# Edge stage of a graph network: gathered rows added by VectorE, destinations' rows as three bf16 parts

## The diff under test

DVE adds the gathered rows (`rows`) and PE's two banks into `act[GATHERED]`; ACT's ReLU then works in place on that buffer, and the identity product goes. The ring of rows is freed by this join (`s_joined`), no longer by PE. The destinations' table is kept as three bf16 parts whose sum is the fp32 value, `hot_t` is bf16, and PE makes three bf16 products for each tile in place of one fp32 product. The parts are made by ACT and DVE in turn at the end of the stage before; the source table and `u0` move to places of their own.

```diff
@@ end_out (ACT, stage before)
-                a.activation(a3.pq[0:B, blocks(e), :, :], out, ACT.Copy).then_inc(s_src, n)
-                a.activation(a3.u0[:, ENDS[e][0] * B:(ENDS[e][-1] + 1) * B], ps[:, KV, 0:n * B], ACT.Copy).then_inc(s_u0, 1)
+                a.activation(src[:, blocks(e), :], out[:, :, 0, :], ACT.Copy).then_inc(s_src, n)
+                a.activation(a3.u0[:, ENDS[e][0] * B:(ENDS[e][-1] + 1) * B], ps[:, KV, 0:n * B], ACT.Copy)
+                a.activation(a3.q_parts[:, blocks(e), 0, :], out[:, :, 1, :], ACT.Copy).then_inc(s_q[0], 1)
+                a.wait_ge(s_ql, e + 1)
+                for j, at in zip(ENDS[e], places(e)):
+                    last = a.activation(a3.q_parts[:, j, 1, :], a3.q_left[:, at, :], ACT.Copy)
+                last.then_inc(s_q[1], 1)
@@ DVE, stage before
+            def end_left(e):
+                n = len(ENDS[e])
+                out = ps[0:B, PR, 0:n * 2 * D].rearrange("p (a w k) -> p a w k", w=2, k=D)
+                v.wait_ge(s_q[0], e + 1)
+                if ENDS[e][-1] >= 4:
+                    v.wait_ge(s_q[2], ENDS[e][-1] - 3)
+                for i, (j, at) in enumerate(zip(ENDS[e], places(e))):
+                    last = v.tensor_tensor(a3.q_left[:, at, :], out[:, i, 1, :], a3.q_parts[:, j, 0, :], ALU.subtract)
+                last.then_inc(s_ql, 1)
+                v.wait_ge(s_q[1], e + 1)
+                for j, at in zip(ENDS[e], places(e)):
+                    v.tensor_tensor(a3.q_parts[:, j, 2, :], a3.q_left[:, at, :], a3.q_parts[:, j, 1, :],
+                                    ALU.subtract).then_inc(s_q[2], 1)
@@ edge stage
-        hot_t = [ph.sb(f"hot_t{s}", [B, W]) for s in range(2)]
+        hot_t = [ph.sb(f"hot_t{s}", [B, W], BF16) for s in range(2)]
@@ POOL, before the gathers of round r
                 if r >= AHEAD:
-                    pool.wait_ge(s_pre[GATHERED], r - AHEAD + 2)
+                    pool.wait_ge(s_joined, r - AHEAD + 1)
@@ DVE
+            def join(r):
+                here = v.snap(r & (AHEAD - 1), min_val=0, max_val=AHEAD - 1)
+                v.wait_ge(s_pre[GATHERED], r + 2)
+                v.wait_ge(s_rows, r * (16 * GT) + 16 * GT)
+                v.tensor_tensor(act[GATHERED].rearrange("p t k -> p (t k)"),
+                                ps[:, 2 * GATHERED:2 * GATHERED + 2, :].rearrange("p b k -> p (b k)"),
+                                rows[:, bass.ds(here, 1), :, :].rearrange("p o a k -> p (o a k)"),
+                                ALU.add).then_inc(s_joined, 1)
+
-            def turned(r, s, wide):
+            def turned(r, s, wide, joined=None):
                 load_range(v, regs, r, s)
                 if wide or s != GATHERED:
                     v.wait_ge(s_src[s], r * 16 + (16 if s != GATHERED else 16 - 16 * ROUNDS))
                     v.tensor_scalar(hot_s[s][0:B, :], src_row[s][:], lane[0:B, :], None, ALU.is_equal).then_inc(s_hot_s[s], 1)
+                if joined is not None:
+                    join(joined)
@@ DVE, round_of
                 if not last:
-                    turned(r + 1, 0, wide)
+                    turned(r + 1, 0, wide, None if wide else r)
@@ PE, inputs
                 else:
-                    for i in range(GT):
-                        pe.matmul(place(s, i), ea_row[:, i * 128:(i + 1) * 128], a3.w_parts[:], start=i % 4 == 0, stop=False,
-                                  skip_group_check=True)
+                    for i in range(GT - 1):
+                        edge_value(i)
                 with pe.Fori(lo, end) as d:
                     n = used[s].next()
                     pe.wait_ge(s_hot_t[s], n)
                     for i in range(GT):
-                        last = pe.matmul(place(s, i), hot_t[s][:, i * 128:(i + 1) * 128],
-                                         a3.pq[0:B, bass.ds(d, 1), 1, :].rearrange("p a k -> p (a k)"),
-                                         start=False, stop=False, skip_group_check=True)
+                        for p in range(3):
+                            last = pe.matmul(place(s, i), hot_t[s][:, i * 128:(i + 1) * 128],
+                                             a3.q_parts[:, bass.ds(d, 1), p, :].rearrange("p a k -> p (a k)"),
+                                             start=False, stop=False, skip_group_check=True)
                     last.then_inc(s_free[s], 1)
                 if sorted_group:
                     last = source(GT - 1)
                 else:
-                    here = pe.snap(r & (AHEAD - 1), min_val=0, max_val=AHEAD - 1)
-                    pe.wait_ge(s_rows, r * (16 * GT) + 16 * GT)
-                    for k in range(2):
-                        last = pe.matmul(ps[:, 2 * s + k, :], g.ident[:],
-                                         rows[:, bass.ds(here, 1), 4 * k:4 * k + 4, :].rearrange("p o a k -> p (o a k)"),
-                                         start=False, stop=True, skip_group_check=True)
+                    last = edge_value(GT - 1)
                 last.then_inc(s_pre[s], 1)
@@ ACT
+            with a.Fori(0, ROUNDS) as r:
+                taken(r, 0)
+                a.wait_ge(s_joined, a.snap(r + 1))
+                a.activation(act[GATHERED], act[GATHERED], ACT.Relu).then_inc(s_act[GATHERED], 1)
```

More of the change, by code:

```diff
@@ L1884, in orders_phase @@
         h_ring = a3.h_ring
-        src = a3.pq[0:B, :, 0, :]
+        src = a3.src[0:B]
         diag = h_f[:, RING * W:RING * W + 4 * B].rearrange("p (a k) -> p a k", k=B)
@@ L1903, in orders_phase @@
         s_src = ph.sem("src")
-        s_u0 = ph.sem("u0")
+        s_q = [ph.sem(f"q{i}") for i in range(3)]
+        s_ql = ph.sem("ql")
         s_out = ph.sem("out")
@@ L2103, in end @@
                 if e:
-                    pe.wait_ge(s_u0, e)
+                    pe.wait_ge(s_ql, e)
+                    pe.wait_ge(s_q[0], e)
                 else:
@@ L2303, in _ @@
                 pool.dma_start(a3.w_parts[3 * i:3 * i + 3, :], g.bias_rows[:, BIAS_EDGE:BIAS_EDGE + D]).then_inc(s_w, 16)
-            pool.dma_start(a3.pq[B:B + 1, :, 0, :],
+            pool.dma_start(a3.src[B:B + 1, :, :],
                            io["mw1"][2 * D:2 * D + 1, :].unsqueeze(1).to_broadcast([1, NB, D])).then_inc(s_w, 16)
@@ L2450, in end_norm @@
                 v.tensor_tensor(mr[:, at], nm[:, at], r[:, at], ALU.mult).then_inc(s_r, 1)
+            def end_left(e):
[11 more added lines that the diff above has]
+                                    ALU.subtract).then_inc(s_q[2], 1)
             sums(0)
             row_out(0)
-            for s in range(NS):
+            for s in range(max(end_at) + 1):
+                if s >= NS:
+                    if s in end_at:
+                        end_left(end_at[s])
+                    continue
                 sk, c = SLOT_OF[s]
@@ L2525, in edge_phase @@
         s_act = [ph.sem(f"act{s}") for s in range(2)]
+        s_joined = ph.sem("joined")
         s_hot = ph.sem("hot")
@@ L2753, in source, with edge_value @@
                     return pe.matmul(place(s, i), hot_s[s][:, i * 128:(i + 1) * 128],
-                                     a3.pq[0:B + 1, bass.ds(at[i], 1), 0, :].rearrange("p a k -> p (a k)"),
+                                     a3.src[0:B + 1, bass.ds(at[i], 1), :].rearrange("p a k -> p (a k)"),
                                      start=i % 4 == 0, stop=False, skip_group_check=True)
+                def edge_value(i):
+                    return pe.matmul(place(s, i), ea_row[:, i * 128:(i + 1) * 128], a3.w_parts[:], start=i % 4 == 0,
+                                     stop=False, skip_group_check=True)
                 if sorted_group:
@@ L2824, in _, with taken @@
             more = a.value_load(g.rounds[0:1, 0:1], min_val=1, max_val=MORE)
-            with a.Fori(0, a.snap(more + ROUNDS)) as r:
+            def taken(r, s):
+                a.wait_ge(s_pre[s], a.snap(r + 2))
+                a.activation(act[s], ps[:, 2 * s:2 * s + 2, :].rearrange("p b (t k) -> p (b t) k", k=D),
+                             ACT.Relu).then_inc(s_act[s], 1)
+            with a.Fori(0, ROUNDS) as r:
+                taken(r, 0)
+                a.wait_ge(s_joined, a.snap(r + 1))
+                a.activation(act[GATHERED], act[GATHERED], ACT.Relu).then_inc(s_act[GATHERED], 1)
+            with a.Fori(ROUNDS, a.snap(more + ROUNDS)) as r:
                 for s in range(2):
-                    a.wait_ge(s_pre[s], a.snap(r + 2))
-                    a.activation(act[s], ps[:, 2 * s:2 * s + 2, :].rearrange("p b (t k) -> p (b t) k", k=D),
-                                 ACT.Relu).then_inc(s_act[s], 1)
+                    taken(r, s)
 def update_phase(nc, g, a3, out):
@@ L2923, in attention_and_messages @@
         store = sb_messages("m_store", [128, NB * 3 * WIDE + 1], BF16)
-        room = store[:, 0:2 * (NB * 2 * D + N)].bitcast(F32)
-        a3.pq = room[:, 0:NB * 2 * D].rearrange("p (b w k) -> p b w k", w=2, k=D)
-        a3.u0 = room[:, NB * 2 * D:NB * 2 * D + N]
```

(4 more changed lines are left out.)

## The computation

```python
def _L3_gnn_ref(h, edge_index, edge_attr, msg_w1, msg_b1, msg_w2, msg_b2, ...):
    src, dst = (edge_index[0], edge_index[1])
    m_in = jnp.concatenate([h[src], h[dst], edge_attr], axis=1)
    msg = jax.nn.relu(m_in @ msg_w1 + msg_b1) @ msg_w2 + msg_b2
    agg = jax.ops.segment_sum(msg, dst, num_segments=h.shape[0])
    ...
```

## Where the time went without the edit

| what | value |
|---|---|
| profiled execution, device time | 3566.42 us |
| its span | 3564.7 us |
| PE busy | 3252.6 us (91%) |
| PE weight loads busy | 2529.9 us (71%) |
| DVE busy | 1620.1 us (45%) |
| ACT busy | 1241.9 us (35%) |
| POOL busy | 898.7 us (25%) |
| granted TensorE clock, mean of the span | 0.971 |
| DMA over the span | 103 GB/s |

### One profiled run, no edit

How to read it: one execution, slowest core, us unless ns; L and a number is a source line. 1 busy time by engine, 2 the same in 40 slices (tenths; PEclk the granted TensorE clock), 3 DMA queues, 4 the chain that set the end, 5 groups by cost and what they waited for, 6 DMA issues and landing times. The chain is left out here.

```text
span 3564.7 us, 82525 instructions
## 1 busy us (share of the span) xinstructions
PE 3252.6 (91%) x23698; PEld 2529.9 (71%) x23699; DVE 1620.1 (45%) x4433; ACT 1241.9 (35%) x3761; POOL 898.7 (25%) x938
## 2 busy tenths in 40 slices
PE   5988998989989989999789999999995999998988
PEld 3656666667764444444489999999884888888887
DVE  7977778889974320000544211111223443444444
ACT  6766777777751220000433222111332111111111
POOL 2000000000020000000067777000225656655550
PEclk8999999999999999999689999999997999999999
DMA  3012222333349378978044333222333434433431
GB/s 85 18 36 71 71 71 89 107 108 116 117 131 233 83 180 193 232 186 192 12 108 126 90 81 81 72 80 72 112 88 93 97 93 95 93 91 89 91 85 65
DMA packets 115781, 368.35 MB, mean 103 GB/s; under 512 B 37613, under 2 KB 54481, under 8 KB 102712
## 3 DMA queue, kind: packets, MB, share of 16 engines
q1 hardware_dynamic: 86647, 334.12, 34.0%
q0 software_dynamic: 25696, 29.21, 5.5%
q10 hardware_dynamic: 3154, 1.60, 0.2%
HBM read 278.22 MB, written 86.61 MB: 102 GB/s over the span
## 5 line engine op out<-in xcount | busy, mean ns | idle before, releaser
L2618 POOL DMA_INDIRECT edge_rows<-src_table,src_idx x432 | 460.5, 1066 | 307.0 <-DMA edge_rows<-src_table,src_idx 172.2
L2288 POOL DMA_INDIRECT slots<-lane,src_idx x352 | 342.1, 972 | 107.6 <-issue 107.6
L2828 ACT ACTIVATE edge_work<-edge_ps 128x1024 f32<-128x1024 f32 x114 | 116.7, 1023 | 702.7 <-PE edge_ps L2783 416.9
L1422 PE MATMUL prop_ps<-rows,y 125*128 125x500 f32 (+1 forms) x798 | 307.6, 545 | 15.2 <-DMA rows<-adj_rows 8.4
L781 ACT ACTIVATE build_place<-build_place,w 128x128 f32<-128x128 bf16 x690 | 265.0, 402 | 142.0 <-DVE build_place L725 101.6
L2797 PEld LDWEIGHTS edge_ps<-edge_work 128*128 128x128 f32 x2128 | 257.2, 195 | 65.7 <-issue 65.7
L851 PE MATMUL build_ps<-build_place 128*128 128x325 bf16 (+1 forms) x1380 | 299.0, 299 | 1.5 <-ACT build_place L781 0.4
L2797 PE MATMUL edge_ps<-edge_work 128*128 128x125 f32 x2128 | 266.2, 279 | 36.2 <-DVE m_agg_t L2667 36.2
L2773 PE MATMUL edge_ps<-m_store,edge_hot_t 125*128 x2128 | 272.3, 282 | 25.4 <-DVE edge_hot_t L2682 25.2
L2773 PEld LDWEIGHTS edge_ps<-m_store,edge_hot_t 125*128 125x128 f32 x2128 | 252.7, 195 | 35.8 <-issue 30.5
L1422 PEld LDWEIGHTS prop_ps<-rows,y 125*128 125x128 f32 x798 | 144.0, 192 | 176.9 <-issue 154.2
(11 more groups left out here) (462 smaller groups left out, 6205.9 us busy)
## 6 DMA issues: line engine op xcount, KB each, us to landing
rows<-adj_rows SPq DMA_DIRECT2D x62, 1367.2 KB
cnt_panels<-build_cnt SPq DMA_DIRECT2D x50, 683.6 KB
adj_rows<-rows SPq DMA_DIRECT2D x25, 1367.2 KB
n<-cnt_panels SPq DMA_DIRECT2D x40, 683.6 KB
orders_panel<-cnt_panels SPq DMA_DIRECT2D x40, 683.6 KB
edge_src_row<-slot_lanes SPq DMA_DIRECT2D x60, 250.0 KB
edge_dst_row<-slot_dst SPq DMA_DIRECT2D x60, 250.0 KB
h<-cnt_panels SPq DMA_DIRECT2D x20, 683.6 KB
```

The source lines that it names most:

```text
L1422: last = pe.matmul(ps[:, c, 0:n * B], (y[0:B] if h else g.h)[:, row, 0:D], rows[slot][:, b0 * B:(b0 + n) * B], start=at == 0, stop=at == N ...
L2288: pool.indirect_dma_start(dr.slots, bass.IndirectOffsetOnAxis(ap=g.src_idx[:, j:j + 1], axis=0), g.pay[:, j, :], None).then_inc(s_scattere ...
L2618: pool.indirect_dma_start(rows[:, r % AHEAD, i, :], None, dr.table, bass.IndirectOffsetOnAxis(ap=g.src_idx[:, t:t + 1], axis=0)).then_inc( ...
L2828: a.activation(act[s], ps[:, 2 * s:2 * s + 2, :].rearrange("p b (t k) -> p (b t) k", k=D), ACT.Relu).then_inc(s_act[s], 1)
```

## Forecast, written ahead of the run

POOL's gather rounds of 14.2 us were taken to bound the kernel, with the last rows landing 31 us before their old use: -31 + 1 - 3 + 3 = -30 us, 3560 - 30 = 3530 us, eight in ten within 3485 to 3556.

## Timing with the edit

Faster: a run takes 1.4% less time than it did.

The kernel with the change takes 3515.25 us (median of 4 runs, 3505.32 to 3517.22), against 3560.25 us for the kernel before (4 runs): a ratio of 0.9864, 95% interval 0.9844 to 0.9883, so 45 us less. Measured again, beside other kernels, it took 3512.51 us, ratio 0.9844 (0.9794 to 0.9894).

What follows compares the result with a forecast made beforehand.

Steps and rivals of the forecast that it cites:

- PE alone would give 3415 us: Whole kernel: limited by PE alone, it would lose some 145 us and end near 3415 us.
- PE's round, estimated at 11.7 us: Side-by-side stretch from about 2700 us: PE's round would fall from about 14.2 to about 11.7 us.
- The identity product takes 102.4 us, and all of that goes: PE's work in the gathered rounds: the change takes 102.4 us of identity products from PE.
- The bf16 parts give 44 us: PE's destination blocks: 24 bf16 products take 1.46 us instead of 1.79 us, 44 us over about 133 passes.
- PE uses up POOL's lead in some 16 rounds, then the join waits: Gathered rounds: faster PE uses up POOL's lead of about 40 us in some 16 rounds; then the join waits for rows.
- The last rows land near 3472 us, and POOL's round may stretch: +3 us: End of gathers: last rows land 31 us before their old use; DVE work and row broadcasts may stretch POOL's round, 3 us.
- The tail behind the last rows changes by -3 us: After the last join: a tail little changed, entered in the sum as -3 us.
- The other side, 3575 us, by a join locked to the landing: Gathered rounds: landings 1 us longer for 45 rounds, one-hots late, +45 us on 3530; slower outcome given 0.07.

Runs made afterwards that it cites:

- the fastest version: Whole change with POOL freed, PE's two register loads moved into the middle of a sum and of the sorted group: 3459.71 us, ratio 0.9711 against the kernel before.

## Looking back

### Why the prediction was right, and what it left out

The main cause of the 45 us (3560.25 to 3515.25 us): PE lost work, and the stage became as fast as POOL can fetch rows, no faster. After the change the join (DVE's add of the gathered rows) waits 66.6 us for rows, where the identity product waited for none. POOL's 432 gathers still take 750 us from first to last issue, because POOL waits for each round's landing before it issues the next (165.1 us in all). With that wait taken away ("POOL freed": two counters for the landings in place of one) the kernel takes 3472 and 3479 us instead of about 3514; with half of the gathers left out it takes 3477 us. With the same wait taken away from the kernel before, nothing happens (3564.58 us, ratio 1.0005).

The rows reach PE late by way of DVE, which stands in the join and makes the next one-hot for the destinations only afterwards: PE's waits for these one-hots were 25.2 us before, 44.8 us with the change, and 24.7 us with the change and POOL freed.

Point by point:

- *PE alone would give 3415 us.* Wrong by some 60 us. With the rows out of the way the whole change takes 3472 to 3479 us. PE's round, estimated at 11.7 us, is (3432.4 - 2758.3) / 53 = 12.7 us by the joins of that kernel; before, it was (3503.0 - 2743.7) / 53 = 14.3 us. The forecast time did not hang on this term, because POOL is slower than both.
- *The identity product takes 102.4 us, and all of that goes.* This term was mis-sized. Of the 1.72 us that the product took in a round, 0.87 us comes back as a longer distance from the sum before the sorted group to that group, 0.6 us of it idle array with no engine to wait for. With the join as the only change (destinations' table and one-hots still fp32) the kernel became 22 us faster, and 25 us with POOL freed. The runs show what the 0.87 us is: PE's two register loads of source table numbers. From the sum across the sorted group to the next sum it takes 5.09 us with the parts and the identity product, 5.95 us without the product, and 5.07 us without the product and without the loads (medians of the rounds with no other wait between). Moved behind the sorted group, the loads carried the gap with them (0.56 us). The product had covered them; 0.87 us over 54 rounds is 47 of the missing 60 us. Leaving them out made the kernel only 21 us faster, since PE's waits for one-hots rose from 24.7 to 40.8 us, and what makes up the rest was not taken apart.
- *The bf16 parts give 44 us.* The result is right, 41 us with the parts as the only change, but partly by luck. The sum had 1.46 us for a block in place of 1.79 us; from start to start the three bf16 products per tile take 1.34 us in a sorted group (3221.99 to 3223.33), which is nearer 60 us over 133 passes. Some of it was given back: the identity product's records took 111.1 us in that kernel, not 102.4, and the granted clock over 2760 to 3430 us fell from 0.98 to 0.95. DVE's one-hot also fell from 818 to 567 ns. The Trainium skill ("VectorE: DVE Perf Modes", What auto-detection actually checks) says that a single-source operation in SBUF whose shapes fit runs in a 2x mode, and in a 4x mode if every tensor is 16-bit with unit steps as well. The trace agrees in direction: with int16 in and the output changed from fp32 to bf16 the operation is 1.44 times as fast, not twice.
- *PE uses up POOL's lead in some 16 rounds, then the join waits.* Right in kind, and softer. One of the first ten joins waits (1.7 us), the next wait comes after some 13 rounds (2911 us), and 28 of 54 joins wait in all. PE's round varies with the number of blocks in a group, so short rounds meet POOL and long ones do not.
- *The last rows land near 3472 us, and POOL's round may stretch: +3 us.* This is the step that made the forecast 15 us too cautious. POOL's stretch from first to last gather shrank from 766.1 to 749.9 us: landing waits 172.2 to 165.1 us, waits for PE 4.6 to none, issue time and its gaps another 5 us. The last join started at 3454.9 us. Why the landings came sooner was not tested. They scatter between profiles: the same kernel in its other profile has 149.1 us of landing waits and 744.0 us from first to last gather.
- *The tail behind the last rows changes by -3 us.* It did, 61.7 to 58.7 us, but the prediction gave no reason, and the tail ran from 57.6 to 63.4 us over all kernels here, so this is luck.
- *The other side, 3575 us, by a join locked to the landing.* Half of it is in the traces. Join and next gather do start 0.04 us apart, and DVE, held in the join, does hand the next one-hots over late: 20 us more waiting of PE. What did not come is the longer landing, as the landing waits fell.

The two parts do not quite add up. With POOL freed, the join alone gives 25 us, the parts alone 46 us, both together 86 to 91 us. The intervals of these gains are 11 to 14 us to either side, so the 15 to 20 us beyond the sum are not certain, and no run says where they would come from.

The granted clock fell as well. Over 2760 to 3430 us the mean was 0.98 before and 0.95 after (views by window: stretch, its length, busy us of PE, its weight loads, DVE, ACT and POOL, then clock, DMA share and GB/s):

```profile
2760.00:3430.00 670.00, 618.35 (x4845) 554.20 (x4845) 280.76 (x380) 95.17 (x93) 400.47 (x377) 0.98 0.40 92
```

```profile
2760.00:3430.00 670.00, 567.55 (x5915) 524.00 (x5914) 328.83 (x453) 103.05 (x99) 405.58 (x384) 0.95 0.42 97
```

With 1.2 and 2.4 GHz as the two levels, a mean lower by 0.03 is 0.06 x 670 = 40 us more at the lower level; by that estimate at most 20 us of PE's work at full clock are lost, and less where PE would have waited anyway. PE waited 1.81 us at 3197 us, and a few us later a sum took 3.09 us instead of 1.95:

```profile
3198.90 1.26 PE L2837 MATMUL edge_ps<-edge_work 128*128 128x125 f32 x9 [1.81 <-DVE m_agg_t L2696]
```

```profile
3205.01 3.09 PE L2837 MATMUL edge_ps<-edge_work 128*128 128x125 f32 x16
```

What the clock costs in time was not measured by itself. It does not rank the kernels: the parts alone show 0.95 too, the change with POOL freed 0.97 and 0.96, and the fastest version 0.95.

The Trainium skill ("Perfetto Trace Analysis", DMA Instruction — SWDGE (GPSIMD)) says that a gather's interval on POOL ends with its descriptors, not with its data. The trace agrees: 4.59 us of wait for a landing stand behind the last of a round's gathers, whose records last 0.944 us in the median.

### What to carry to other kernels

Before a busy engine is relieved, write down the round time of each engine that feeds it, its waits for itself included: here POOL's 14 us lay idle-looking at 60% busy and became the limit at once. When it does, look for a wait that is only bookkeeping; one counter for all rounds forced POOL to drain each round, and two counters were worth about 40 us. A few long operations also cover the issue of what follows, so count what stands behind them (register loads, loop heads) before their whole length is booked as gain. Where such loads can go has to be tried: at the end of a sum they left the array idle, and so did a place behind the sorted group, while one load in the middle of a sum cost nothing visible.

### What the runs showed of the hardware

PE's two register loads of four values each left the array idle for 0.5 to 0.7 us before the next product, and lengthened the way from one sum to the next by 0.88 us (5.95 us with them, 5.07 us without). With the identity product (two products of 512 columns, four records) and a sum ahead of them they did not show (5.09 us). Of two loads put into runs of fp32 products, the one in the middle of a sum did not show, and the one in the middle of the sorted group lengthened it from 1.57 to 1.94 us. From start to start, 24 bf16 products of 128 columns with their weights took 1.34 us in a sorted group, 0.056 us each, and 8 fp32 products took 1.79 us, 0.22 us each, so three bf16 parts cost 0.75 of one fp32 product.
